# Graph attention by two passes on one core: three bank pairs for the second pass, and the first pass beside it by halves

### What is the reference?

```python
scores = einsum('hbnd,hbdm->hbnm', f_self, f_other)
masked = a_h * scores
masked = where(masked >= 0, masked, 0.2 * masked) / sqrt(16)
masked = masked + where(a_h == 0, -1e9, 0.0)
attn = softmax(masked) * where(a_h == 0, 0, 1)
node_features = relu(einsum('bhnm,bhmo->bhno', attn, feats) + bias)
x = layernorm(x + node_features)
# three layers, the last without relu:
H = relu(A @ (X @ Wm.T) + X @ Ws.T + b)
x = layernorm(x + H)
```

### What was edited?

Pass B takes the three bank pairs in turn at every step (`s % 3`) and waits for the exponential of three units back. The pass A units before pass B alternate between `pA` and the second pair of `pB`; there are 180 of them in every graph, the first included. The 108 units that are left run beside pass B by halves of 500 columns, one half a step for 216 steps, in the bank `misc`; each half has its own matmul, its own maximum instruction and its own column in `cm`. TensorE's order in a step is exponent, half of pass A, scores, values. In the convolutions the units start at slot 24 instead of 36.

```diff
-AHEAD = 176
-FIRST = 60
+AHEAD = 180
-A_FROM = 36
+A_FROM = 24
...
-def unit_a(b, s):
-    if b == 0:
-        n = FIRST + s
-        return n if n <= LAST_A else None
+def half_a(s):
     n = AHEAD + s // 2
-    return n if n <= LAST_A and s % 2 == 0 else None
+    return (n, s % 2) if n <= LAST_A else (None, -1)
...
+def count_a(b, n, a=1):
+    return b * (2 * ALL - AHEAD) + n + 1 + (n - AHEAD + a if n >= AHEAD else 0)
...
-        def bank_a(b, n):
-            return pB[:, 1, :, :] if n < early(b) and n % 2 else pA[:, :, :]
+        def bank_a(n):
+            return pB[:, 1, :, :] if n % 2 else pA[:, :, :]
...
-            i = place_alone(b, s)
-            if i < 0:
-                return pB[:, s % 2, :, :]
-            return (pB[:, s % 2, :, :], pB[:, s % 2, :, :], pA[:, :, :])[i] if i < 3 else bank_b(b, s - 3)
+            return (pB[:, 0, :, :], pB[:, 1, :, :], pA[:, :, :])[s % 3]
...
+            def half_scores_a(b, n, a):
+                t, j, h = n // TILE_UNITS, n // H % NJ, n % H
+                if n % UNITS == 0 and a == 0:
+                    pe.wait_ge(fs_in[n // UNITS], (b + 1) * 96)
+                take_misc(max_done, count_a(b, n, a))
+                mm(misc[0:P, 0:C], FS[0:KS, h, P * t:P * t + P],
+                   FO[0:KS, h, PIECE * j + C * a:PIECE * j + C * a + C], start=True, stop=True).then_inc(sn_full, 1)
...
             def scores_b(b, s):
...
-                    if place < 2 and s >= 2:
-                        pe.wait_ge(exp_done, b * ALL * 2 + 2 * (s - 2) + 1 + a)
-                    elif place > 2:
+                    if s >= 3:
                         pe.wait_ge(exp_done, b * ALL * 2 + 2 * (s - 3) + 1 + a)
...
+            def half_maximum_a(b, n, a):
+                p, h = n // H, n % H
+                if h == 0 and a == 0:
+                    dve.wait_ge(m16_ready, b * NC * PIECES + p + 1)
+                dve.wait_ge(sn_full, count_a(b, n, a))
+                pu, at = misc[0:P, 0:C], 2 * (p % NJ) + a
+                v.tensor_tensor_reduce(pu, pu, M16[:, p % 3, C * a:C * a + C], 1.0, NEG,
+                                       ALU.add, ALU.max, cm[:, p // NJ % 2, h, at:at + 1]).then_inc(max_done, 1)
```

More of the change, by code:

```diff
@@ L82, with unit_a @@
 VALUES_AT = (40, 60, 80)
-def unit_a(b, s):
-    if b == 0:
-        n = FIRST + s
-        return n if n <= LAST_A else None
+def half_a(s):
     n = AHEAD + s // 2
-    return n if n <= LAST_A and s % 2 == 0 else None
[L94 to L108, removed]
+    return (n, s % 2) if n <= LAST_A else (None, -1)
+def unit_a(s):
+    n, a = half_a(s)
+    return n if a == 1 else None
+def count_a(b, n, a=1):
+    return b * (2 * ALL - AHEAD) + n + 1 + (n - AHEAD + a if n >= AHEAD else 0)
 def projected(s):
@@ L146, in build @@
         ident16 = sb("ident16", [128, 128], BF16)
-        cm = sb("cm", [P, 2, H, NJ], F32)
+        cm = sb("cm", [P, 2, H, 2 * NJ], F32)
         mx = sb("mx", [P, H], F32)
@@ L255, in banks, with bank_b @@
             return ap.rearrange("p (a c) -> p a c", a=2)
-        def bank_a(b, n):
-            return pB[:, 1, :, :] if n < early(b) and n % 2 else pA[:, :, :]
-        def place_alone(b, s):
-            return s - ALONE[min(b, 1)]
-        def bank_b(b, s):
-            i = place_alone(b, s)
-            if i < 0:
-                return pB[:, s % 2, :, :]
-            return (pB[:, s % 2, :, :], pB[:, s % 2, :, :], pA[:, :, :])[i] if i < 3 else bank_b(b, s - 3)
+        def bank_a(n):
+            return pB[:, 1, :, :] if n % 2 else pA[:, :, :]
+        def bank_b(s):
+            return (pB[:, 0, :, :], pB[:, 1, :, :], pA[:, :, :])[s % 3]
         def stored(n):
@@ L355, in step @@
             def step(b, s):
-                n = unit_a(b, s)
+                n = unit_a(s)
                 if n is not None:
@@ L414, in _ @@
                     sp.dma_start(bcol[F * i:F * i + F, l:l + 1], bb[l].unsqueeze(1)).then_inc(g_loaded, 16)
-            for n in range(FIRST):
+            for n in range(AHEAD):
                 step_a(0, n)
@@ L472, in scores_a @@
                     pe.wait_ge(fo_in, (b + 1) * 96)
+                if n < 2:
                     if b >= 1:
[L474 to L478, removed]
+                        pe.wait_ge(ht_done, (b - 1) * (GROUPS * (LAYERS + 1)) + 2 + n)
+                else:
+                    pe.wait_ge(max_done, count_a(b, n - 2))
                 for a in range(2):
-                    last = mm(bank_a(b, n)[0:P, a, 0:C], FS[0:KS, h, P * t:P * t + P],
+                    last = mm(bank_a(n)[0:P, a, 0:C], FS[0:KS, h, P * t:P * t + P],
                               FO[0:KS, h, PIECE * j + C * a:PIECE * j + C * a + C], start=True, stop=True)
                 last.then_inc(sn_full, 1)
+            def half_scores_a(b, n, a):
[5 more added lines that the diff above has]
+                   FO[0:KS, h, PIECE * j + C * a:PIECE * j + C * a + C], start=True, stop=True).then_inc(sn_full, 1)
             def turn_shift(b, t):
@@ L501, in step_a @@
             def step_a(b, n):
-                if n < ALL:
-                    scores_a(b, n)
+                scores_a(b, n)
                 if n % TILE_UNITS == 3 and n >= TILE_UNITS:
@@ L509, in scores_b @@
                 i, pair = s // PAIRS, s % PAIRS
-                place = place_alone(b, s)
                 if s == 1:
-                    pe.wait_ge(max_done, b * ALL + early(b))
-                if place == 2:
-                    pe.wait_ge(max_done, (b + 1) * ALL)
+                    pe.wait_ge(max_done, count_a(b, AHEAD - 1))
                 for a in range(2):
                     h = 2 * pair + a
-                    if place < 2 and s >= 2:
-                        pe.wait_ge(exp_done, b * ALL * 2 + 2 * (s - 2) + 1 + a)
-                    elif place > 2:
+                    if s >= 3:
                         pe.wait_ge(exp_done, b * ALL * 2 + 2 * (s - 3) + 1 + a)
-                    last = mm(bank_b(b, s)[0:P, a, 0:C], FO[0:KS, h, P * (i % T):P * (i % T) + P],
+                    last = mm(bank_b(s)[0:P, a, 0:C], FO[0:KS, h, P * (i % T):P * (i % T) + P],
                               FS[0:KS, h, C * (s // UNITS):C * (s // UNITS) + C], start=True, stop=True)
@@ L532, in exponent_b @@
                     h = 2 * pair + a
-                    mm(bank_b(b, s)[0:P, a, 0:C], FO[0:KX, h, P * (i % T):P * (i % T) + P], FQ[:, k % 2, h, :],
+                    mm(bank_b(s)[0:P, a, 0:C], FO[0:KX, h, P * (i % T):P * (i % T) + P], FQ[:, k % 2, h, :],
                        start=False, stop=True, skip_group_check=True).then_inc(sx_full, 1)
@@ L552, in step @@
                     exponent_b(b, s - 2)
-                n = unit_a(b, s)
+                n, a = half_a(s)
                 if n is not None and n < ALL:
-                    scores_a(b, n)
-                values = s % 2 == 1 and 0 <= s - 5 < ALL
-                if values and not alone(b, s):
+                    half_scores_a(b, n, a)
+                if s < ALL:
+                    scores_b(b, s)
+                if s % 2 == 1 and 0 <= s - 5 < ALL:
                     values_b(b, (s - 5) // 2)
-                if n is not None and n % TILE_UNITS == 3:
+                if a == 1 and n % TILE_UNITS == 3:
                     turn_shift(b, n // TILE_UNITS - 1)
@@ L565, in step @@
                     project((b + 1) * NC + c)
[L566 to L569, removed]
             def messages(b, l, j):
@@ L695, in maximum_a @@
                     dve.wait_ge(m16_ready, b * NC * PIECES + p + 1)
-                dve.wait_ge(sn_full, b * ALL + n + 1)
-                pu = bank_a(b, n)[0:P, :, 0:C]
+                dve.wait_ge(sn_full, count_a(b, n))
+                pu = bank_a(n)[0:P, :, 0:C]
                 v.tensor_tensor_reduce(pu, pu, banks(M16[:, p % 3, :]), 1.0, NEG,
                                        ALU.add, ALU.max, cm[:, p // NJ % 2, h, p % NJ:p % NJ + 1]).then_inc(max_done, 1)
+            def half_maximum_a(b, n, a):
[6 more added lines that the diff above has]
+                                       ALU.add, ALU.max, cm[:, p // NJ % 2, h, at:at + 1]).then_inc(max_done, 1)
             def shift_step(b, t, i):
@@ L704, in shift_step @@
                 if i == 0:
-                    dve.wait_ge(max_done, b * ALL + (t + 1) * TILE_UNITS)
-                    v.tensor_reduce(mx[:, :], cm[:, t % 2, :, :], AX.X, ALU.max).then_inc(stat, 1)
+                    last = (t + 1) * TILE_UNITS - 1
+                    dve.wait_ge(max_done, count_a(b, last))
+                    v.tensor_reduce(mx[:, :], cm[:, t % 2, :, 0:2 * NJ if last >= AHEAD else NJ], AX.X, ALU.max
+                                    ).then_inc(stat, 1)
                 else:
@@ L721, in before_relu @@
                 since, t = (n + 1) % TILE_UNITS, (n + 1) // TILE_UNITS - 1
-                if n < ALL:
-                    maximum_a(b, n)
                 if t >= 0 and since == 2:
@@ L736, in relu_b @@
                 dve.wait_ge(sm_full, b * ALL + s + 1)
```

(17 more changed lines are left out.)

### What did one profiled run look like?

One profiled execution on the slowest core, in us unless ns is written; L12 is line 12 of the kernel. 1 busy time (PEld: TensorE's weight loads), 2 busy tenths in 40 slices (PEclk: granted clock), 3 DMA queues, 4 the chain that ended last, 5 costly groups with the idle time before them and its releaser, 6 DMA issues.

```text
span 6910.1 us, 97180 instructions
## 1 busy us (share of the span) xinstructions
PE 6466.1 (94%) x35760; PEld 2543.0 (37%) x35760; DVE 5894.1 (85%) x8789; ACT 2780.6 (40%) x5206; POOL 1951.6 (28%) x1879
## 2 busy tenths in 40 slices
PE   5999999999999999999999999999999999999999
PEld 1333343333433334333343334433344333433334
DVE  5999789997899878998789987899878998789981
ACT  0444503554035540455305552055621556115560
POOL 1333212332133321333213331133312333123320
PEclk9999999999999999999999999999999999999999
DMA  4443423334233342333423334243333334333310
GB/s 105 116 110 107 108 79 104 104 97 101 82 106 102 98 103 82 104 104 99 99 82 109 101 103 92 82 110 102 109 85 90 104 101 111 83 94 103 99 53 6
DMA packets 278007, 661.76 MB, mean 96 GB/s; under 512 B 90330, under 2 KB 129946, under 8 KB 277018
## 3 DMA queue, kind: packets, MB, share of 16 engines
q1 hardware_dynamic: 277530, 655.55, 36.0%
HBM read 630.81 MB, written 24.58 MB: 95 GB/s over the span
## 4 chain that ended last, share of the span: by engine, by line
PE 62%; DVE 21%; ACT 11%; issue 3%; DMA 1%; SPq 0%; ACTq 0%; POOL 0%; DVEq 0%; POOLq 0%
PE pB L653 14%; PE pO L545 13%; PE pB L521 12%; ACT E L974 11%; PE pB L533 9%; DVE pA L698 7%; DVE pB L738 7%; PE pA L480 5%; PE pB L480 4%; DVE pB L698 2%; PE pB L657 1%; PE pO L578 1%; PE pA L533 1%; PE misc L489 1%; PE pA L521 1%
## 5 line engine op out<-in xcount | busy, mean ns | idle before, releaser
L974 ACT ACTIVATE E<-pB 125x500 f32<-125x500 f32 x4274 | 2272.1, 585 | 1764.2 <-PE pB L533 1763.6
L738 DVE SCALAR_TENSOR_TENSOR pB<-pB,MT 125x1000 f32<-125x1000 f32 x2137 | 2601.9, 1219 | 350.0 <-PE pB L521 347.6
L698 DVE CUSTOM_DVE_ANT_0 pA<-pA,M 125x1000 f32<-125x1000 f32 x1658 | 1991.7, 1201 | 272.9 <-PE pA L480 252.3
L521 PE MATMUL pB<-FS,FO 96*125 96x500 bf16 x4274 | 1548.8, 410 | 134.7 <-ACT E L974 13.2
L1103 POOL TENSOR_SCALAR M<-A 125x1000 bf16<-125x1000 f32 x576 | 594.6, 1032 | 2799.0 <-DVE cm L698 1593.3
L533 PE MATMUL pB<-FQ,FO 98*125 98x500 bf16 x4274 | 1287.4, 383 | 43.5 <-DVE pB L738 39.6
L653 PE MATMUL pB<-AT,M3S 125*64 125x500 fp8e4 x10368 | 1250.1, 379 | 38.0 <-DVE M3S L889 37.9
L545 PE MATMUL pO<-E,VA 125*17 125x500 f32 x9216 | 1193.9, 590 | 4.0 <-ACT E L974 4.0
L521 PEld LDWEIGHTS pB<-FS,FO 96*125 96x125 bf16 x4274 | 541.6, 134 | 1569.9 <-ACT E L974 1505.9
L480 PE MATMUL pA<-FO,FS 96*125 96x500 bf16 x3316 | 1034.3, 394 | 63.1 <-DVE cm L698 63.1
L1113 POOL TENSOR_SCALAR MT<-AT 125x1000 bf16<-125x1000 f32 x576 | 592.8, 1029 | 1707.1 <-issue 1541.1
(11 more groups left out here) (84 smaller groups left out, 2453.5 us busy)
## 6 DMA issues: line engine op xcount, KB each, us to landing
A<-in_adj SPq DMA_DIRECT2D x576, 437.5 KB
AT<-in_adj_turned SPq DMA_DIRECT2D x576, 437.5 KB
A<-in_adj SPq DMA_DIRECT2D x576, 50.8 KB
AT<-in_adj_turned SPq DMA_DIRECT2D x576, 50.8 KB
scratch<-M3S SPq DMA_DIRECT2D x48, 375.0 KB, 4.2
FS<-scratch SPq DMA_DIRECT2D x288, 62.5 KB, 3.0
FO<-scratch SPq DMA_DIRECT2D x48, 375.0 KB, 12.6
E<-in_x_turned SPq DMA_DIRECT2D x8, 750.0 KB, 22.7
```

Source lines behind the costliest of these rows:

```text
L521: last = mm(bank_b(b, s)[0:P, a, 0:C], FO[0:KS, h, P * (i % T):P * (i % T) + P], FS[0:KS, h, C * (s // UNITS):C * (s // UNITS) + C], start ...
L698: v.tensor_tensor_reduce(pu, pu, banks(M16[:, p % 3, :]), 1.0, NEG, ALU.add, ALU.max, cm[:, p // NJ % 2, h, p % NJ:p % NJ + 1]).then_inc(m ...
L738: v.scalar_tensor_tensor(out=pu, in0=pu, scalar=0.0, op0=ALU.max, in1=MT[:, e % RING, s // PAIRS % 2, :].unsqueeze(1).broadcast_to([P, 2, C]),
L974: nc.scalar.activation(E[0:P, s % 4, C * a:C * a + C], bank_b(b, s)[0:P, a, 0:C], ACT.Exp, scale=0.2).then_inc(exp_done, 1)
```

### How long did it take before?

| what | value |
|---|---|
| time, median of 3 runs | 6907.28 us (6906.47 to 6910.03) |
| the profiled execution | 6911.89 us, span 6910.1 us |
| TensorE busy | 6466.1 us, 94% of the span |
| VectorE busy | 5894.1 us, 85% |
| ScalarE busy | 2780.6 us, 40% |
| chain that ended last, by engine | PE 62%, DVE 21%, ACT 11% |
| granted TensorE clock, mean | 0.989 |

### What did the forecast say?

The prediction took VectorE as nearly full where the change acts. Later graphs at -13 us, seven times, give -90 us; the first graph adds +36 us; the sum is about -54 us, 6853 us, range 6765 to 6960 us.

### Did it help?

Run time went down by 2.2%.

The changed kernel takes 6755.36 us (median of 4, 6754.39 to 6756.14) against 6908.65 us of the kernel before: a ratio of 0.9777, 95% interval 0.976 to 0.9793. It is 153 us faster.

What follows compares the result with a forecast made beforehand.

Steps and rivals of the forecast that it cites:

- VectorE sets the step: Pass B beside pass A: the new step is 1.85 us if VectorE sets it, 2.36 less 0.51 us.
- the two-pair wait: Pass B, later graphs: the 1.92 us step includes a wait for scores needing a free bank pair; three pairs remove it.
- the step of 1.86 us: Pass B beside pass A: 1.85 us from VectorE, put at 1.86 us because turnings in `misc` sometimes hold a half back.
- VectorE's own pace: Pass B, first graph before the change: the 2.36 us step, with one relu and one whole maximum, is VectorE's own.
- The fixed cost of a half: Pass A maxima: 512 columns take 0.69 us, 1000 take 1.20 us, so a half saves only about 0.51 us.
- the first graph and the convolutions: First graph: +152 us ahead, -116 us in pass B, sum +36 us; convolutions: four more units cost about 2 us.
- The strongest way to the other side: Single bank, pass B: taking turns and turnings keep the step at 1.95 us, time near 7010 us; slower by over 0.2%: 0.25.

### Why was the prediction right in direction and wrong in size?

**The main cause of the 153 us** is that the relus of pass B beside pass A ceased to wait for their scores, so that VectorE sets the step there. In a later graph VectorE waited 31.9 us for scores in 198 steps, 0.16 us a step; after the change it waits for none. VectorE is busy 0.02 us a step longer, with two halves in place of one whole unit every second step (348.47/198 = 1.76 us busy a step before, 313.42/176 = 1.78 after), and waits for the bank `misc` add 0.04 us: 1.92 - 0.16 + 0.02 + 0.04 = 1.82 us, the measured step.

It took two parts of the change together: the third bank pair for pass B, and TensorE doing the scores ahead of the values (and of the turnings and projections of the step). The kernels with these two crossed, all with the halves and 180 units ahead, show it:

| pass B beside pass A | scores behind the values | scores ahead of the values |
|---|---|---|
| two pairs | 1.0407 (step 2.06 us) | 1.1322 (2.45 us) |
| three pairs | 1.0269 (2.02 us) | 0.9777 (1.82 us), the change |

Times are ratios to the kernel before, whose own step is 1.92 us. Taken one after the other, in hundredths of the 6908.65 us: the first graph with 176 ahead +0.64% (+44 us); then the halves in the shared bank, with four more units ahead, +3.43% (+237 us); then the third pair -1.38% (-95 us); then the order -4.92% (-340 us). The sum is -2.2%. The shares come from different runs of the kernel before and hold for this sequence alone: with two pairs the new order costs 9.2%.

**Right in part: the two-pair wait.** The prediction put the longer step of a later graph down to scores that wait for a free bank pair, and said that three pairs remove this wait. TensorE's weight loads of the scores did wait 161.6 us for ScalarE in 380 us of a later graph, and in the changed kernel that wait is gone from the same stage. But it was only one of two hindrances: 27.3 of VectorE's 31.9 us of waiting fell on relus whose scores TensorE did right behind the values, and in the lines shown the exponential that frees the pair and the values end at the same time. To take away either alone leaves the other: with the third pair and the old order a step takes 2.02 us, with two pairs and the new order 2.45 us.

**Missing: the order of TensorE.** The prediction said "Three pairs remove that wait" and did not price the order, though the diff moves it. With the scores put back behind the values, the turnings and the projections, three pairs made the kernel 2.7% slower than before: the relus waited 0.21 us a step on average, 18.9 of 30.9 us behind the values (1.03 us each time) and 11.1 us behind turnings. The Trainium skill, page "PSUM — Partial Sum Buffer", section "Engine vs sequencer instructions", says that TensorE's matmuls start and complete in program order, while a weight load may overlap matmuls that are still running; the late relus behind the values agree with it. The sum of the prediction took VectorE to be full after the change, which holds only with both parts. That its direction came out is partly luck: it rests on a removal of the wait that the third pair alone did not bring.

**Wrong in size: the step of 1.86 us.** This is the term that failed: the prediction took the 2.36 us of the first graph as "VectorE's own pace", took 0.51 us off for the half, and added 0.01 us for the shared bank. The step measured 1.81 to 1.82 us, and 216 steps x 8 graphs x 0.045 us are 78 of the 99 us by which the forecast gain was short.

- The base was not VectorE's own pace, since relus were late in the first graph too. From the start of a maximum to the start of the relu behind it, it took 1.20 us on average in the first graph, and 1.11 us in the later ones, where that relu was in time. Over the 220 steps that is 0.08 us a step. Only 0.03 of it is listed as a wait (5.9 us); the rest is 55 relus that began when the accumulator read of 0.14 us had ended instead of with it, so that the engine shows no idle time.
- The half saved about what was forecast: 1.11 us less 0.59 us is 0.52 us.
- In the other direction, the waits for the shared bank are 6.6 us in 176 steps, 0.04 us where 0.01 had been allowed, and from a relu's start to the next half's start it takes 0.02 us longer than to a whole maximum.

Together -0.08 - 0.01 + 0.03 + 0.02 = -0.04 us against the forecast step. The lines behind these times are the first graph's wait before, then a maximum that the relu follows in time (before, a later graph), one that it follows late (before, the first graph), and a half (after):

```profile
DVE pB L738 <- PE pB L521: 5.9, 22, 0.5
...
1360.70 1.20 DVE L698 CUSTOM_DVE_ANT_0 pA<-pA,M 125x1000 f32<-125x1000 f32 x1
1361.81 0.14 DVE L698 DVE_READ_ACCUMULATOR2_ANT cm<- 125x1 f32 x1
1361.81 1.24 DVE L738 SCALAR_TENSOR_TENSOR pB<-pB,MT 125x1000 f32<-125x1000 f32 x1
...
400.05 1.19 DVE L698 CUSTOM_DVE_ANT_0 pA<-pA,M 125x1000 f32<-125x1000 f32 x1
...
401.16 0.14 DVE L698 DVE_READ_ACCUMULATOR2_ANT cm<- 125x1 f32 x1
401.30 1.21 DVE L738 SCALAR_TENSOR_TENSOR pB<-pB,MT 125x1000 f32<-125x1000 f32 x1
...
1300.25 0.67 DVE L690 CUSTOM_DVE_ANT_0 misc<-misc,M 125x500 f32<-125x500 f32 x1
...
1300.84 1.24 DVE L730 SCALAR_TENSOR_TENSOR pA<-pA,MT 125x1000 f32<-125x1000 f32 x1
```

**Right: VectorE sets the step.** With the half's maximum over 250 columns instead of 500 the step fell to 1.66 us and the time to 0.9392 of the kernel before; with the half's matmul over 250 columns the step stayed at 1.81 us. The fixed cost of a half was also rightly seen: 1000, 500 and 250 columns took about 1.20, 0.678 and 0.420 us, so some 0.16 us are paid by each instruction. The Trainium skill, page "VectorE: DVE Perf Modes", section "The TRN2 errata", gives (N + 151)/0.96 ns for an addition of N fp32 columns. Used as an estimate for the masked maximum here, which is another instruction, it gives 678 ns at 500 columns and 418 at 250; the trace agrees, with 678 and 420 ns.

**Right, with small errors: the first graph and the convolutions.** The prediction has the first graph lose, since 120 units of pass A go ahead of pass B there. They were forecast at +152 us and cost 150; pass B of the first graph was forecast at -116 us and gave -132, so the first graph lost 18 us and not 36. With 176 instead of 60 units ahead in its first graph and nothing else changed, the kernel before took 44 us more. Four more units in the convolutions were forecast at +2 us; the mean stretch grew from about 288 to 290 us.

**The strongest way to the other side**, a step of 1.95 us from taking turns in the single bank, did not come. The turnings did hold the half back, but only for 0.04 us a step. With the old order the same three pairs gave 2.02 us, which is above that step, but there VectorE waited for scores and not for halves.

**Left open:** the third pair without the halves was not tried, since whole units of pass A need the bank pair that pass B would take. The scores were not moved ahead of the values alone, or of the turnings and projections alone, so the price of the order is not split between them.

### What carries over to other kernels?

A buffer more and the order of the in-order engine that fills it are one change: price them together, since here, with the halves, either without the other left the kernel slower than it was before the change. Of two pieces of work on an in-order engine, put first the one that the bottleneck waits for, but only when its own operands are surely free; with one buffer too few, the same order makes everything behind it wait. When the step is forecast from a row of a stretch that looks full, look for work that starts late in it, also where no idle time is listed, and take times from start to start.

### What did the runs show that I had not expected?

- The same move of the scores ahead of the values gained 4.9% with three bank pairs and lost 9.2% with two.
- Splitting pass A's units into halves cost 3.4% by itself (with four more units ahead), step 2.06 us against 1.92, though VectorE had idle time in both. With the third pair and the new order VectorE is busy only 0.02 us a step longer than before the change.
- A late relu need not show as idle time: the accumulator read of 0.14 us that follows each maximum fills the gap, and a relu that is late by less than that leaves no wait in the list.
- TensorE busy 95% of the span did not set the step: taking 250 columns from each of its 1728 halves left the step at 1.81 us, against 1.82.
